# A decoder layer on eight cores: new issue orders on four engines, two normalisations on ScalarE, hidden rounding all on VectorE

**Profiler page.** One profiled execution on the slowest core, in us unless ns is written; L12 is line 12 of the kernel. 1 busy time (PEld: TensorE's weight loads), 2 busy tenths in 40 slices (PEclk: granted clock), 3 DMA queues, 4 the chain that ended last, 5 costly groups with the idle time before them and its releaser, 6 DMA issues.

```text
span 146.7 us, 1394 instructions; the slowest of 8 cores (141.5 to 146.7 us)
## 1 busy us (share of the span) xinstructions
PE 101.8 (69%) x438; PEld 66.8 (45%) x438; DVE 113.6 (77%) x202; ACT 52.9 (36%) x126; POOL 67.7 (46%) x72
## 2 busy tenths in 40 slices
PE   5897699999999990979579979995700291020581
PEld 5684376888657660768367424443100040020350
DVE  0506699929598999964799898899799959999921
ACT  3141404434749886296030110037400330182230
POOL 6551016313977738050466560600697054186820
PEclk9998857858888886557857888886555557555555
DMA  4999999990000000000000000000000000000002
GB/s 111 236 300 290 332 366 335 328 335 18 2 0 7 0 0 0 0 0 0 0 0 0 0 0 4 0 0 0 0 0 0 2 0 0 0 0 0 0 0 71
DMA packets 2023, 10.05 MB, mean 68 GB/s; under 512 B 224, under 2 KB 480, under 8 KB 1120
## 3 DMA queue, kind: packets, MB, share of 16 engines
q1 hardware_dynamic: 2016, 9.96, 21.6%
HBM read 9.70 MB, written 0.26 MB: 68 GB/s over the span
## 4 chain that ended last, share of the span: by engine, by line
DVE 45%; PE 37%; DMA 9%; issue 3%; POOL 1%; SPq 1%; ACT 1%; DVEq 0%
PE bank L582 13%; DMA ffn_raw<-up_w 9%; PE bank L684 7%; DVE xn L874 5%; DVE res L1029 5%; PE bank L605 3%; PE bank L704 3%; PE bank L628 3%; PE bank L743 2%; DVE kq L976 2%; DVE wv_raw L975 2%; PE bank L766 2%; DVE kq L959 2%; DVE row_min L884 2%; DVE T L881 2%
## 5 line engine op out<-in xcount | busy, mean ns | idle before, releaser
L582 PE MATMUL bank<-xnT,wkq_raw 128*128 128x256 f32 x64 | 20.0, 474 | 1.7 <-DMA wkq_raw<-wkq 1.0
L346 POOL TENSOR_TENSOR ffn_raw<-ffn_raw,w_s 128x1024 bf16<-128x1024 bf16 x6 | 11.6, 1927 | 13.3 <-DVE ffn_raw L959 13.3
L704 PE MATMUL bank<-ctx_sb,xn2T 128*128 128x512 f32 x32 | 17.2, 699 | 0.0
L582 PEld LDWEIGHTS bank<-xnT,wkq_raw 128*128 128x128 f32 x64 | 14.7, 239 | 4.8 <-DMA wkq_raw<-wkq 1.4
L336 POOL TENSOR_TENSOR w_y<-w_y,w_m 128x1024 f32<-128x1024 f32 x6 | 13.7, 2287 | 6.2 <-DVE w_m L956 6.2
L322 POOL TENSOR_TENSOR kq_prod<-kq 128x256 f32<-128x256 f32 x8 | 6.5, 807 | 20.1 <-ACT kq L503 20.1
L293 POOL TENSOR_TENSOR ln_rstd<-ln_var,minus_half 128x1 f32<-128x1 f32 x6 | 3.4, 574 | 23.0 <-DVE ln_var L870 21.8
L339 POOL TENSOR_TENSOR ffn_raw<-w_y,w_m 128x1024 bf16<-128x1024 f32 x6 | 12.8, 2132 | 0.5
L898 DVE TENSOR_REDUCE w_s<-ffn_raw 128x128 f32<-128x2048 f32 x3 | 6.8, 2282 | 6.8 <-DMA ffn_raw<-gate_w 4.3
L719 PE MATMUL bank<-ident_b,ffn_raw 128*128 128x128 bf16 x48 | 5.4, 281 | 9.2 <-ACT kq L466 8.7
L704 PEld LDWEIGHTS bank<-ctx_sb,xn2T 128*128 128x128 f32 x32 | 7.0, 222 | 8.6 <-issue 8.2
(11 more groups left out here) (152 smaller groups left out, 230.4 us busy)
## 6 DMA issues: line engine op xcount, KB each, us to landing
wkq_raw<-wkq SPq DMA_DIRECT2D x4, 512.0 KB, 12.2
ctx_sb<-ctx_t SPq DMA_DIRECT2D x2, 1024.0 KB, 26.0
ffn_raw<-gate_w SPq DMA_DIRECT2D x1, 1024.0 KB, 9.0
ffn_raw<-up_w SPq DMA_DIRECT2D x1, 1024.0 KB, 13.3
ffn_raw<-down_w SPq DMA_DIRECT2D x1, 1024.0 KB, 16.9
wv_raw<-wv_down SPq DMA_DIRECT2D x1, 1024.0 KB, 19.4
wo_sb<-wv_up SPq DMA_DIRECT2D x1, 1024.0 KB, 23.4
x_all<-x SPq DMA_DIRECT2D x1, 258.0 KB, 3.0
```

Of the source, the lines that this page charges most:

```text
L346: nc.gpsimd.tensor_tensor(blocks_of(q), blocks_of(q), spread(w_s[:, n, S8, nb]), ALU.mult).then_inc(w_done, 1)
L582: m = nc.tensor.matmul(dst, w[:, c], xnT[:, c], start=(c == 0), stop=(c == EC - 1))
L704: m = nc.tensor.matmul(y_ps[q], xn2T[:, h, c], ctx_sb[:, 2 * q:2 * q + 2, c], start=(c == 0), stop=(c == EC - 1))
```

**Starting point.**

- median of 3 runs: 148.08 us (146.62 to 148.25)
- profiled execution: 148.53 us, span of its slowest core 146.7 us
- spans of all cores: 141.5 to 146.7 us
- busy, VectorE / TensorE / GpSimd / ScalarE: 113.6 / 101.8 / 67.7 / 52.9 us
- chain that ended last, by engine: VectorE 45%, TensorE 37%, DMA 9%

**Task.**

```python
# attention: every row attends to columns at or right of it (triu, zeros masked)
scores = jnp.einsum('nbsd,nbSd->nbsS', K, Q) / jnp.sqrt(jnp.float32(d))
scores = jnp.where(jnp.triu(scores) == 0, jnp.finfo(jnp.float32).min, jnp.triu(scores))
attn = jax.nn.softmax(scores, axis=-1)
v_down = jnp.einsum('nbss,nbsd->nbsd', attn, inp_down)     # the diagonal alone
delta_e = jnp.mean(jnp.einsum('nbsd,nde->nbse', v_down, WV_up), axis=0)
# rounding to 4 bits
sc = jnp.clip(amax / FP4_MAX * global_scale, 0.0, FP8_MAX)  # amax of each block of 16
dq = sc.astype(jnp.float8_e4m3fn).astype(jnp.float32) / global_scale
q = jnp.sign(xb) * _FP4_VALS[jnp.digitize(jnp.clip(jnp.abs(xb) / dq, 0.0, FP4_MAX), _FP4_MIDS)]
# feed-forward, every operand rounded as above
hidden = jax.nn.silu(gate_out) * up_out
return nvfp4_linear(hidden, down_w, s_in_down[0])
# the layer
x = x + _L0_attn_ref(_layernorm(x), ...)
x = x + _L0_xattn_ref(_layernorm(x), itok_S_0_31, ctx_1024)
x = x + _L0_ffn_ref(_layernorm(x), ...)
```

**Modification.**

- Loads: gate and up weights come right behind the first key/query group, ahead of groups 2 to 4.
- The normalisations of layer norms 2 and 3 go to ScalarE: `res * rstd + shift`, with `shift = -mean * rstd` from a one-column VectorE instruction. The first stays on VectorE.
- The hidden product: the scales are computed for each token half by itself, and all four pieces of 128 x 512 are rounded with the squared step, clipped and scaled on VectorE. The GpSimd passes (two rounding passes for each of two pieces, scaling for three pieces) and two floors are gone.
- The causal mask: one matmul of 512 columns sets a whole bank ahead of the scores (zeros where nothing is masked), in place of four of 128 columns behind them for each pair of banks in `scores0`, and of eight in `scores1`.
- All four lists are in a new order. On GpSimd the rounding of weight chunks 4 and 5 comes ahead of `rstd(1, 1)`, and scaling of chunks 4 and 5 ahead of `rstd(2, 1)`.

```diff
             sp.dma_start(x_all[:], x).then_inc(x_in_done, 16)
-            for g in range(GROUPS):
+            sp.dma_start(wkq_raw[:, 0], wkq[0]).then_inc(wkq_in[0], 16)
+            for i in range(2):
+                sp.dma_start(ffn_raw[:, i]..., (gate_w, up_w)[i]).then_inc(w_in[i], 16)
+            for g in range(1, GROUPS):
                 sp.dma_start(wkq_raw[:, g], wkq[g]).then_inc(wkq_in[g], 16)
...
+            def normalise(i, h, dst):                                  # ScalarE
+                act.wait_ge(ln_shifted[i][h], 1)
+                nc.scalar.activation(dst, res[:, h], ACT.Identity, bias=ln_shift[:, i, h:h + 1], scale=ln_rstd[:, i, h:h + 1]).then_inc(xn_ready[i][h], 1)
...
+            def shift(i, h):                                           # VectorE
+                dve.wait_ge(ln_ready[i][h], 1)
+                nc.vector.tensor_scalar(ln_shift[:, i, h:h + 1], ln_mv[:, i, h, 0:1], ln_rstd[:, i, h:h + 1], -1.0, ALU.mult, ALU.mult).then_inc(ln_shifted[i][h], 1)
...
             def hidden_round(h, j):
+                q = h_q[:, h, cols]
                 dve.wait_ge(h_m_full[h], j + 1)
-                round_square(h_q[:, h, cols], h_m[:, h, cols], h_y[:, h, cols]).then_inc(h_rounded[h], 1)
+                step(round_square(q, h_m[:, h, cols], h_y[:, h, cols]))
+                step(clip(q))
                 nc.vector.tensor_tensor(blocks_of(q), blocks_of(q), spread(h_s[:, S8, h, half_blocks(j)]), ALU.mult).then_inc(hq_done[h][j], 1)
...
             def scores0(m):
+                for ps in banks:
+                    mask_bank(ps[:], tri_neg[:].unsqueeze(1).to_broadcast([P, 2, S]))
+                pe.wait_ge(kq_ready, 2 * m + 2)
...
 # GpSimd, the end of the list
-            weight_scale(1)
-            rstd(1, 0)
-            weight_scale(2)
-            weight_round(3)
-            weight_quotients(4)
-            rstd(1, 1)
-            weight_quotients(5)
-            rstd(2, 0)
-            weight_scale(3)
-            rstd(2, 1)
-            weight_round(4)
-            weight_round(5)
-            weight_scale(4)
-            weight_scale(5)
-            hidden_round(0)
-            hidden_scale(1, 0)
-            hidden_scale(0, 0)
-            hidden_round(1)
-            hidden_scale(0, 1)
+            weight_quotients(4)
+            weight_round(3)
+            weight_scale(1)
+            rstd(1, 0)
+            weight_quotients(5)
+            weight_round(4)
+            weight_round(5)
+            rstd(1, 1)
+            weight_scale(2)
+            weight_scale(3)
+            rstd(2, 0)
+            weight_scale(4)
+            weight_scale(5)
+            rstd(2, 1)
...
 # VectorE, the end of the list
-            normalise(2, 1, res[:, 1], xn3[:, 1])
-            x_scales(1)
-            hidden_product(0, 0)
-            quantise_x(1)
+            shift(2, 1)
+            hidden_product(0, 0)
+            x_scales(1)
+            hidden_product(0, 1)
+            quantise_x(1)
...
+            hidden_scales(0)
             hidden_product(1, 0)
             hidden_product(1, 1)
+            hidden_quotients(0, 0)
             hidden_max(1)
+            hidden_quotients(0, 1)
+            hidden_round(0, 0)
+            hidden_scales(1)
+            hidden_quotients(1, 0)
+            hidden_quotients(1, 1)
+            hidden_round(0, 1)
+            hidden_round(1, 0)
+            hidden_round(1, 1)
+            add_ffn(0)
             add_ffn(1)
```

More of the change, by code:

```diff
@@ L69, in decoder_layer @@
         ident_b = sb("ident_b", [P, P], BF16)
-        tri_neg = sb("tri_neg", [P, P], BF16)
+        tri_neg = sb("tri_neg", [P, 2 * P], BF16)
         pair_sel = sb("pair_sel", [P, 2])
@@ L90, in decoder_layer @@
         ln_rstd = sb("ln_rstd", [P, 3, HALVES])
+        ln_shift = sb("ln_shift", [P, 3, HALVES])
         kq = sb("kq", [P, PAIRS, 2, S])
@@ L162, in decoder_layer @@
         ln_ready = [[sem(f"ln{i}_ready{h}") for h in range(HALVES)] for i in range(3)]
+        ln_shifted = [[sem(f"ln{i}_shifted{h}") for h in range(HALVES)] for i in range(3)]
         xn_ready = [[sem(f"xn{i}_ready{h}") for h in range(HALVES)] for i in range(3)]
@@ L206, in decoder_layer @@
         hid_ready = [sem(f"hid{h}_ready") for h in range(HALVES)]
-        h_clipped = [sem(f"h{h}_clipped") for h in range(HALVES)]
-        h_m_ready, h_sum = sem("h_m_ready"), sem("h_sum")
-        h_rounded = [sem(f"h{h}_rounded") for h in range(HALVES)]
         hq_done = [[sem(f"hq{h}_done{j}") for j in range(2)] for h in range(HALVES)]
@@ L367, in _ @@
             nc.gpsimd.memset(attn[:], 0.0).then_inc(attn_zero, 1)
-            nc.gpsimd.affine_select(out=tri_neg[:], in_=tri_neg[:], compare_op=ALU.is_ge, fill=-1.0, base=0,
+            nc.gpsimd.affine_select(out=tri_neg[:, 0:P], in_=tri_neg[:, 0:P], compare_op=ALU.is_ge, fill=-1.0, base=0,
                                     pattern=[[1, P]], channel_multiplier=-1).then_inc(const_done, 1)
@@ L377, in _ @@
             rstd(0, 1)
-            find_layers()
+            attention_residual()
             product(0)
             product(1)
+            find_layers()
             product(2)
             product(3)
-            attention_residual()
+            weight_round(0)
             product(4)
             product(5)
+            weight_scale(0)
             product(6)
-            weight_round(0)
+            weight_round(1)
             product(7)
-            weight_scale(0)
-            weight_round(1)
             weight_round(2)
+            weight_quotients(4)
+            weight_round(3)
             weight_scale(1)
             rstd(1, 0)
-            weight_scale(2)
-            weight_round(3)
-            weight_quotients(4)
-            rstd(1, 1)
             weight_quotients(5)
-            rstd(2, 0)
-            weight_scale(3)
-            rstd(2, 1)
             weight_round(4)
             weight_round(5)
+            rstd(1, 1)
+            weight_scale(2)
+            weight_scale(3)
+            rstd(2, 0)
             weight_scale(4)
             weight_scale(5)
-            hidden_round(0)
-            hidden_scale(1, 0)
-            hidden_scale(0, 0)
-            hidden_round(1)
-            hidden_scale(0, 1)
+            rstd(2, 1)
         @block.scalar
         def _(act):
+            def normalise(i, h, dst):
+                act.wait_ge(ln_shifted[i][h], 1)
+                nc.scalar.activation(dst, res[:, h], ACT.Identity, bias=ln_shift[:, i, h:h + 1], scale=ln_rstd[:, i, h:h + 1]).then_inc(xn_ready[i][h], 1)
             def copy_tokens():
@@ L479, in hidden_magic @@
                 cols = slice(j * HALF_I, (j + 1) * HALF_I)
-                f, scale = ((ACT.Abs, MAGIC), (ACT.Square, ROOT))[h]
-                nc.scalar.activation(h_m[:, h, cols], h_y[:, h, cols], f, scale=scale).then_inc(h_m_full[h], 1)
+                nc.scalar.activation(h_m[:, h, cols], h_y[:, h, cols], ACT.Square, scale=ROOT).then_inc(h_m_full[h], 1)
             def copy_xn2T(h):
@@ L506, in _ @@
             project(0)
-            copy_head_rows()
             project(1)
-            copy_scores0(0)
-            copy_scores0(1)
             project(2)
             project(3)
+            weight_magic(0)
+            copy_scores0(0)
+            project(4)
+            copy_scores0(1)
+            copy_scores0(2)
+            weight_magic(1)
+            project(5)
             exp0(0)
-            copy_scores0(2)
             copy_scores0(3)
-            project(4)
-            project(5)
-            weight_magic(0)
             project(6)
             exp0(1)
-            project(7)
+            weight_magic(2)
+            copy_scores0(4)
+            copy_scores0(5)
+            copy_weights(0)
             exp0(2)
             exp0(3)
-            copy_scores0(4)
-            copy_scores0(5)
-            weight_magic(1)
+            copy_scores1(0)
+            project(7)
+            copy_head_rows()
+            exp0(4)
             copy_scores0(6)
@@ L529, in _ @@
             copy_scores0(7)
-            exp0(4)
-            weight_magic(2)
-            copy_scores1(0)
             copy_scores1(1)
+            copy_value(1)
             exp0(5)
-            copy_value(1)
             exp0(6)
+            exp0(7)
             diagonal_exp(0)
-            exp0(7)
-            exp1(0)
+            copy_value(2)
+            weight_magic(3)
+            weight_magic(4)
+            copy_value(3)
+            copy_attnT(0)
             copy_scores1(2)
             copy_scores1(3)
+            exp1(0)
             exp1(1)
-            copy_attnT(0)
-            copy_value(2)
-            copy_value(3)
             exp1(2)
             exp1(3)
+            normalise(1, 0, xn2[:, 0])
+            copy_weights(1)
+            copy_xn2T(0)
             diagonal_exp(1)
-            weight_magic(3)
-            copy_weights(0)
+            weight_magic(5)
             copy_attnT(1)
-            copy_xn2T(0)
-            copy_weights(1)
```

(176 more changed lines are left out.)

28 lines of the change are left out of this document (1 added, 27 removed).

**Forecast.** The prediction took VectorE, slowed by GpSimd, to bound the kernel from 103 us to the end. Its sum was 148.1 - 6.5 - 4.7 - 1 + 1, about 136.9 us, range 132 to 142.

**Effect.** New time over old: 0.942, so faster.

The changed kernel took 139.82 us (median of 4 runs, 139.41 to 140.08) beside 148.07 us for the kernel before: ratio 0.942, 95% interval 0.937 to 0.947. The forecast was 136.9 us, with a range of 132 to 142.

A forecast was written before the change was run, and what follows sets the result against it.

The forecast's parts named there:

- The end: From 103 us to the end: VectorE, slowed by GpSimd passes, gains 6.5 us, then 4.7 us in the hidden product.
- the second step: Hidden product: 20.3 us from last token scaling to last hidden scaling, from 23.7, and 1.3 us less behind; about 4.7 us.
- The normalisation: Last normalisation, moved to ScalarE: 2.2 us falls to an estimated 0.7 us with its shift, within the 6.5 us.
- The loads, 1 us: Up weights land some 3 to 4 us sooner, weight work starts earlier; counted as 1 us gained, as TensorE bounds much.
- The middle: Attention and layers by token: moved GpSimd passes slow VectorE, over 90% busy, and wider masks cost TensorE; 1 us taken back.
- The strongest way to the other side: Layer norms in the middle: roots behind GpSimd passes, normalisations behind weight copies, some 3 us per token half; 149 us, slower 0.06.

**Why the prediction was right in its range, and 2.9 us short.**

**The end, forecast and main cause: right.** The prediction said that from 103 us on VectorE was slowed by GpSimd, and priced two steps: 6.5 us up to the last token scaling and 4.7 us behind it. Measured on the slowest cores: 6.4 us (13.1 to 6.7 us) and 5.2 us (30.6 to 25.4 us). Within the second step the rounding came as counted, at 20.5 us beside 20.3; the part behind the last hidden scaling gained 2.0 us, where 1.3 us had been counted. The main cause of the measured 8.25 us is that GpSimd's passes left the end of the kernel. With the rounding and scaling of two weight chunks put back there, and the clips, transposes and copies that follow them, the stage from the last moments of the last layer norm to the end took 41.0 us in place of 32.1, of 43.8 before. Of these 8.9 us, 5.7 us lie ahead of the last token scaling, where nothing but GpSimd's passes had come back; the two clips behind it are at most 0.9 us. With only the hidden product's rounding given back to GpSimd, in the old order, the stage took 35.4 us. The two shares, 8.9 and 3.4 us, sum to a little more than the 11.7 us that the stage gained, so they overlap. The clock is not the reason: it was 0.52 in this stage before and 0.56 to 0.68 after, but with the passes put back the stage took its 41.0 us at 0.57 to 0.62.

With the passes put back, a VectorE operation on 16 columns that reads two inputs from SBUF, the on-chip memory, took 2.04 us and ended 0.04 us after the GpSimd pass beside it, which had started first; alone it takes 0.17 us. The Trainium skill ("SBUF — State Buffer", section "Who interferes with whom") states that a VectorE instruction with two inputs in SBUF contends with a GpSimd instruction that reads SBUF, and the trace agrees. The same section of the Trainium skill states, for VectorE's two-port modes, that the engine that issues first has the shared pair of ports for its whole instruction and the other is blocked fully; the end times here, 0.04 us apart, look the same for an operation with two inputs.

**The normalisation, wrong reason.** At the end of the kernel it was counted as 2.2 us falling to 0.7 because ScalarE does it. There the engine made no difference: with all four normalisations of layer norms 2 and 3 back on VectorE the stage from the last moments to the end stayed at 32 us, and the last normalisation took 0.41 us. In the middle it made one that was not counted: two of four took 2.01 us there, and the kernel 143.73 us, ratio 0.963 in place of 0.942. In both GpSimd had started its next pass 0.07 us before the normalisation that it had released.

**The loads, 1 us: not settled.** The up weights landed 2.9 us sooner, where 3 to 4 us had been forecast. With the old order of loads the kernel took 140.78 us, ratio 0.948 (0.937 to 0.959) beside 0.942 (0.937 to 0.947).

**The middle, the step that failed.** The prediction took 1 us back for GpSimd passes beside VectorE and for wider masks at TensorE, and 1 us off for the loads, so it had the last moments of the last layer norm where they were. They came 2.5 us later on the slowest core. The first moments behind attention came 3.7 us later, at nearly the same granted clock up to there (0.77 before, 0.76 after), and the layers by token gave 1.1 us back. The masks went the other way: small masks in place of wide ones took the kernel to 143.17 us, 0.962 of the kernel before in place of 0.942, and one call of `scores1`, the scores of the second token half, takes 2.97 us with them and 1.99 us without. GpSimd's passes cost little there: with those of two weight chunks and the clips behind them out of the middle, the stretch between the first and the last moments took 26.8 us in place of 27.8, on cores with a clock of 1.00 in both, and that is at most 1.0 us for the passes. What the prediction did not look at was the TensorE list: eight diagonal products of almost no work feed the attention weights, and the new order put the last behind two value projections. VectorE, which the prediction had as 90% busy there, was idle for 3.42 us on the slowest core (0.83 us on a core with a clock of 0.97 there). With that one call moved up the kernel took 135.23 us, ratio 0.908. These 3.4 points are some 5 us, more than the forecast's whole error of 2.9 us.

So the total came close partly by luck: in the middle the masks saved time that was counted as a cost, and the place of one small product cost time that was not counted.

**The strongest way to the other side**, reciprocal roots delayed by 3 us behind GpSimd's passes, did not come: each of the four roots of layer norms 2 and 3 waited for its variance and not for GpSimd, which was idle before it for 5.0, 2.3, 0.3 and 0.9 us on the slowest core. ScalarE too was idle before each of the four normalisations, for 0.55 us or more, so none stood behind a weight copy. On the fastest core one root did stand behind a pass: it started 0.83 us after its variance, where 0.09 us is usual, far from 3 us.

**What to carry to other kernels.**

When VectorE bounds a stage, look at what GpSimd does beside it: an instruction of 0.2 us that takes 2 us can be a wait for another engine's pass. Moving the passes to an earlier stage gave most of 8.9 us here, and cost at most 1.0 us there. When lists are reordered, price each list, not the busiest one alone: find the smallest piece of work that releases the critical engine and see what stands ahead of it. An engine that computes a value for another and then takes up long work on a shared path can win the race against its own consumer, as it did for two of four normalisations here; giving the consumer to a third engine was worth 2 points of the time.

**What the runs showed of the hardware that was not expected.**

The cores of one execution differ by 10.0 us (127.6 to 137.6), against 5.2 us before (141.5 to 146.7), though all do the same work. The end stage is alike on all (31.9 to 32.3 us), so the difference lies ahead of it, and goes with the granted clock. The changed kernel, 44 to 60 us; columns are start and end, length, busy us (instructions) of PE, PEld, DVE, ACT and POOL, then the clock, DMA share and GB/s. First core 2, the slowest, then core 0:

```profile
44.00:60.00 16.00, 16.00 (x72) 12.57 (x71) 7.80 (x14) 8.38 (x25) 6.88 (x4) 0.71 0.01 2
```

```profile
44.00:60.00 16.00, 11.70 (x83) 9.26 (x82) 12.18 (x24) 12.39 (x36) 8.74 (x5) 0.97 0.01 2
```

At 0.71 TensorE is never idle and VectorE has work for half the time; at 0.97 TensorE is through with more instructions in 11.7 us, and VectorE is busy for 12.2. The two cores part early: core 2 was granted 0.77 from 12 to 16 us and 0.50, the level of 1.2 GHz, from 16 to 20 us; core 0 stayed at 1.00, the level of 2.4 GHz. Before that TensorE had waited for the weights' maxima, on core 2 from 11.2 to 12.7 and from 13.3 to 15.6 us, on core 0 from 13.5 to 16.0 us only. Later core 2 held 0.81 for 16 us (24 to 40).
